# Small matmuls widened to 128 columns, weights prepared a stage ahead, and projections reordered, in a two-layer transformer with a mixture of experts

### Which function is being tuned?

```python
Q, K = _apply_rope(x @ Wq.T, cos, sin), _apply_rope(x @ Wk.T, cos, sin)     # layer 0, by heads
q = q / jnp.linalg.norm(q, axis=-1, keepdims=True).clip(1e-12) * qk_temp     # layer 1
k = k / jnp.linalg.norm(k, axis=-1, keepdims=True).clip(1e-12)
...
logits = xt @ gate_w
top_p, top_i = lax.top_k(softmax(logits), 2)
h = gelu(buf[e] @ w1[e] + b1[e]);  y = h @ w2[e] + b2[e] + gelu(buf[e] @ wd[e]) @ wu[e]
sh = gelu(xt @ sw1 + sb1) @ sw2 + sb2 + gelu(xt @ swd) @ swu
out = sum over the two choices of y[slot] * w + 0.2 * sh
```

### Which lines change?

It has four parts. Matmuls with 1, 8 or 20 columns get 128 or 120: the same few columns are repeated, and only the first copy is read. In the projections the norm has two buffers and centres two batches ahead, two result banks are used in turn where there were three, and the small matmuls are laid between the two halves of each product. The shared expert's weights are loaded and split during the rows stage. The weights of expert 0 are loaded during the shared stage and split in its last two batches, once the rows are sent, into memory that the rows held. The modulation also waits for its two halves of weights one by one.

```diff
+def repeated(x, times):
+    rows, n = x.shape
+    return x.rearrange("p (o n) -> p o n", o=1).broadcast_to([rows, times, n])
...
-                            mm = pe.matmul(ps_mod[:, l, m, :], wmod[:, l, c, m * P:(m + 1) * P],
-                                           cond_silu[:, l, c, :], start=(c == 0), stop=(c == DT - 1))
+                            mm = pe.matmul(ps_mod[:, l, m, :].rearrange("p (r b) -> p r b", b=B),
+                                           wmod[:, l, c, m * P:(m + 1) * P],
+                                           repeated(cond_silu[:, l, c, :], P // B), start=(c == 0), stop=(c == DT - 1))
...
-                mm = pe.matmul(self.ps_var[:, q:q + 1], self.sq[b % self.deep][:, c, q * P:(q + 1) * P], self.k.mean_of[:, 0:1],
+                mm = pe.matmul(self.ps_var[:, q, :], self.sq[b % self.deep][:, c, q * P:(q + 1) * P], self.k.mean_of[:, :],
...
-        ps_x = [ps(pre + f"ps_x{t}", [P, S]) for t in range(ROT)]
+        ps_x = [ps(pre + f"ps_x{w}", [P, S]) for w in range(2)]
...
-        norm = TokenNorm(k, pre + "ln", sb, ps, L.n, SA, CA, lambda b, c: h[b % 2][:, c, :], ones)
+        norm = TokenNorm(k, pre + "ln", sb, ps, L.n, SA, CA, lambda b, c: h[b % 2][:, c, :], ones, 2)
...
-                        mm = pe.matmul(ps_s[:, q, :], sq[t][0:r, q * P:(q + 1) * P], by_head[t][0:r, :],
+                        mm = pe.matmul(ps_s[:, q, 0:P // HEADS * HEADS].rearrange("p (r n) -> p r n", n=HEADS),
+                                       sq[t][0:r, q * P:(q + 1) * P], repeated(by_head[t][0:r, :], P // HEADS),
...
                 for b in range(B):
-                    product(b, 0)
-                    if b + 1 < B:
-                        norm.pe_var(pe, b + 1)
-                    product(b, 1)
-                    if b + 1 < B:
-                        norm.pe_wide(pe, b + 1)
...
+                    more, old = b + 1 < B, unit and b > 0
+                    product(b, 0, 0)
+                    if old:
+                        head_sums(b - 1, 2, range(QT))
+                    elif more:
+                        norm.pe_var(pe, b + 1, FRONT)
+                    product(b, 0, 1)
+                    if more:
+                        norm.pe_var(pe, b + 1, range(QT) if old else BACK)
                     if b + 2 < B:
                         norm.pe_mean(pe, b + 2)
                     if unit:
-                        head_sums(b, 1)
...
+                        head_sums(b, 0, FRONT)
+                    product(b, 1, 0)
                     if unit:
-                        head_sums(b, 2)
+                        head_sums(b, 0, BACK)
+                    if b > 0:
+                        turn_v(b - 1)
+                    product(b, 1, 1)
...
                 for b in range(B):
+                    more, old = b + 1 < B, unit and b > 0
                     turn(b, 0)
-                    if unit and b > 0:
+                    if old:
                         invert(b - 1)
-                    if b + 1 < B:
+                    if b + 2 < B:
+                        norm.dve_centre(dve, b + 2)
+                    if more:
                         norm.dve_diag(dve, b + 1)
...
     # rows stage
+                for dst, name in ((w1, "sw1"), (w2, "sw2")) + small:
+                    sp.dma_start(dst.ap(), ins[name]).then_inc(s_w, 16)
...
+                for n, (dst, src) in enumerate(((w1_2, w1[:, :, :]), (w2_2, w2[:, :, :]), (h2, h[:, :, batch(0)]))):
+                    pool.wait_ge(s_high, n + 1)
+                    pool.tensor_tensor(dst[1][:, :, :], src, dst[0][:, :, :].bitcast(FP32), ALU.subtract).then_inc(s_low, 1)
...
+                    if b in (1, 2, 3):
+                        dst, src = ((w1_2, w1[:, :, :]), (w2_2, w2[:, :, :]), (h2, h[:, :, batch(0)]))[b - 1]
+                        act.copy(dst[0][:, :, :], src).then_inc(s_high, 1)
...
     # shared stage
-                for dst, name in ((w1, "sw1"), (b1, "sb1"), (wd, "swd"), (w2, "sw2"), (wu, "swu"), (b2, "sb2")):
-                    sp.dma_start(dst.ap(), ins[name]).then_inc(s_w, 16)
...
+                for w, name in enumerate(("w1", "w2")):
+                    wait(sp, s_raw_low, 2 * w)
+                    sp.dma_start(raw[:, :], ins["exp_" + name][0:1].rearrange("o p a n -> p (o a n)")).then_inc(s_raw, 16)
...
+                for w in range(2):
+                    for q in range(2):
+                        pool.wait_ge(s_raw_high, 2 * w + q + 1)
+                        pool.tensor_tensor(piece(w, q, 1), raw_part(q), piece(w, q, 0).bitcast(FP32), ALU.subtract).then_inc(s_raw_low, 1)
...
+                act.wait_ge(s_send, 16 * TOP * TT)
...
                 for u in range(2):
+                    act.wait_ge(s_raw, 16 * (u + 1))
+                    for q in range(2):
+                        act.copy(piece(u, q, 0), raw_part(q)).then_inc(s_raw_high, 1)
                     one(B - 2 + u, u, u == 1)
...
     # expert stage
+                sp.sem_inc(s_w[0], 16 * WEIGHTS)
                 for u in range(2):
-                    load_weights(u, u)
                     load_rows(u, u)
+                load_weights(1, 1)
...
-                act.wait_ge(s_w[0], 16 * WEIGHTS)
-                high_small(0)
-                for piece in range(CHUNKS):
-                    high(0, piece)
+                act.sem_inc(s_small_high, SMALL)
+                act.sem_inc(s_w_high, CHUNKS)
```

More of the change, by code:

```diff
@@ L138, in phase_modulation @@
         mag = sb("mod_mag", [P, 2, DT, B])
-        ps_mod = ps("mod_ps", [P, 2, 6 * DT, B])
-        s_cond, s_wmod, s_const = k.sem("mod_cond_in"), k.sem("mod_wmod_in"), k.sem("mod_const_in")
+        ps_mod = ps("mod_ps", [P, 2, 6 * DT, P])
+        s_cond, s_const = k.sem("mod_cond_in"), k.sem("mod_const_in")
+        s_wmod = [k.sem(f"mod_wmod_in{l}") for l in range(2)]
         s_x, s_silu, s_mm = k.sem("x_in"), k.sem("mod_silu"), k.sem("mod_product")
@@ L305, in act_square, with pe_var @@
         act.activation(self.sq[w][:, :, :], self.xc[w][:, :, :], ACT.Square).then_inc(self.s_squared, 1)
[L307 to L310, removed]
+    def pe_var(self, pe, b, tiles=range(QT)):
+        if 0 in tiles:
+            pe.wait_ge(self.s_squared, b + 1)
+            wait(pe, self.s_std, b)
+        for q in tiles:
             for c in range(DT):
-                mm = pe.matmul(self.ps_var[:, q:q + 1], self.sq[b % self.deep][:, c, q * P:(q + 1) * P], self.k.mean_of[:, 0:1],
+                mm = pe.matmul(self.ps_var[:, q, :], self.sq[b % self.deep][:, c, q * P:(q + 1) * P], self.k.mean_of[:, :],
                                start=(c == 0), stop=(c == DT - 1))
-        mm.then_inc(self.s_var, 1)
+        if QT - 1 in tiles:
+            mm.then_inc(self.s_var, 1)
     def act_std(self, act, b):
@@ L457, in _, with product @@
             def _(pe):
[L458 to L468, removed]
+                FRONT, BACK = range(QT // 2), range(QT // 2, QT)
+                def product(b, t, c):
+                    m = ROT * b + t
+                    if c == 0:
+                        if t == 0:
+                            pe.wait_ge(norm.s_h, b + 1)
+                        wait(pe, s_free, m - 1)
+                        if t == 1:
+                            wait(pe, s_vT, b)
+                    lhs = wq[:, c, t * P:(t + 1) * P] if t < DT else wkv[:, c, :]
+                    mm = pe.matmul(ps_x[m % 2][:, :], lhs, h[b % 2][:, c, :], start=(c == 0), stop=(c == DT - 1))
+                    if c == DT - 1:
+                        mm.then_inc(s_prod, 1)
                 def turn_v(b):
@@ L475, in turn_v, with head_sums, spread @@
                     mm.then_inc(s_vtr, 1)
-                def head_sums(b, t):
+                def head_sums(b, t, tiles):
                     r = rows[t]
[L480 to L483, removed]
-                        mm = pe.matmul(ps_s[:, q, :], sq[t][0:r, q * P:(q + 1) * P], by_head[t][0:r, :],
+                    if 0 in tiles:
+                        pe.wait_ge(s_sq, ROT * b + t + 1)
+                        if t == 0:
+                            wait(pe, s_len, b)
+                    for q in tiles:
+                        mm = pe.matmul(ps_s[:, q, 0:P // HEADS * HEADS].rearrange("p (r n) -> p r n", n=HEADS),
+                                       sq[t][0:r, q * P:(q + 1) * P], repeated(by_head[t][0:r, :], P // HEADS),
                                        start=(t == 0 and q == 0), stop=(t == ROT - 1 and q == QT - 1))
-                    mm.then_inc(s_sum, 1)
-                def spread(b, t):
+                    if QT - 1 in tiles:
+                        mm.then_inc(s_sum, 1)
+                def spread(b, t, tiles):
                     r = rows[t]
-                    pe.wait_ge(s_uscale, ROT * b + t + 1)
-                    wait(pe, s_unit, ROT * b + t)
-                    for q in range(QT):
+                    if 0 in tiles:
+                        pe.wait_ge(s_uscale, ROT * b + t + 1)
```

(118 more changed lines are left out.)

112 lines of the change are left out of this document (58 added, 54 removed).

### Where does the old version spend its time?

How to read it: one execution, slowest core, us unless ns; L and a number is a source line. 1 busy time by engine, 2 the same in 40 slices (tenths; PEclk the granted TensorE clock), 3 DMA queues, 4 the chain that set the end, 5 groups by cost and what they waited for, 6 DMA issues and landing times. The chain is left out here.

```text
span 2708.0 us, 43742 instructions
## 1 busy us (share of the span) xinstructions
PE 2310.3 (85%) x16000; PEld 1491.2 (55%) x16000; DVE 1663.4 (61%) x2622; ACT 1205.3 (45%) x1731; POOL 865.4 (32%) x1226
## 2 busy tenths in 40 slices
PE   6758888888887799998995997878996999999952
PEld 4421221222121477775563765566775999999951
DVE  2768999999996533333763664553333666666634
ACT  1325888888887043442332333034542333333310
POOL 0441111111110022221443111006703666666556
PEclk9777999999999899999875999889997999999985
DMA  4452222222221200000233443430202222222124
GB/s 162 146 178 83 72 68 66 72 68 68 70 68 55 78 1 0 0 0 23 92 104 109 134 133 113 146 118 10 101 14 92 76 77 76 77 76 76 40 64 150
DMA packets 164917, 213.66 MB, mean 79 GB/s; under 512 B 24784, under 2 KB 123760, under 8 KB 161648
## 3 DMA queue, kind: packets, MB, share of 16 engines
q1 hardware_dynamic: 158576, 194.21, 22.1%
q0 software_dynamic: 6144, 16.79, 2.0%
HBM read 110.14 MB, written 99.61 MB: 77 GB/s over the span
## 5 line engine op out<-in xcount | busy, mean ns | idle before, releaser
L993 DVE TENSOR_REDUCE att_top<-att_ps_m 128x1 f32<-128x512 f32 x1024 | 635.6, 684 | 30.6 <-PE att_ps_m L903 29.5
L979 ACT ACTIVATE att_prob<-att_ps_s 128x1024 f32<-128x1024 f32 x512 | 502.9, 1024 | 94.1 <-PE att_ps_s L921 94.1
L903 PE MATMUL att_ps_m<-att_kx,att_qx 56*128 56x512 bf16 x1024 | 331.3, 393 | 87.4 <-DVE att_top L993 73.6
L921 PE MATMUL att_ps_s<-att_qx,att_kx 59*128 59x512 bf16 x1024 | 319.4, 387 | 2.1 <-ACT att_prob L979 1.8
L903 PEld LDWEIGHTS att_ps_m<-att_kx,att_qx 56*128 56x128 bf16 x1024 | 81.4, 93 | 421.8 <-DVE att_top L993 349.7
L2157 POOL TENSOR_TENSOR exp_hid_low<-exp_hid,exp_hid_high 128x256 fp32r<-128x256 f32 x320 | 245.5, 791 | 208.4 <-DVE exp_hid_high L2190 208.4
L933 PE MATMUL att_ps_o<-att_prob,att_v 128*32 128x512 f32 x2048 | 273.6, 606 | 0.8 <-ACT att_prob L979 0.5
L2190 DVE CAST exp_hid_high<-exp_hid 128x256 fp32r<-128x256 f32 x320 | 132.1, 424 | 135.5 <-ACT exp_hid L2120 133.8
L124 PE MATMUL exp_ps_h<-exp_x_low,exp_w_high 128*128 128x256 f32 x640 | 193.7, 303 | 2.8 <-POOL exp_w_low L2146 2.8
L2120 ACT ACTIVATE exp_hid<-exp_ps_h,exp_b 128x256 f32<-128x256 f32 x320 | 152.2, 476 | 87.7 <-PE exp_ps_h L126 80.2
L837 POOL TENSOR_TENSOR att_neg<-att_zero,att_top 128x16 f32<-128x16 f32 x64 | 14.2, 221 | 543.4 <-DVE att_top L993 543.4
(11 more groups left out here) (282 smaller groups left out, 5282.9 us busy)
## 6 DMA issues: line engine op xcount, KB each, us to landing
o_rows<-att_o SPq DMA_DIRECT2D x96, 256.0 KB, 2.2
exp_w<-in_exp_w SPq DMA_DIRECT2D x16, 1024.0 KB
att_qx<-q_parts SPq DMA_DIRECT2D x128, 112.0 KB
q_parts<-prj_parts SPq DMA_DIRECT2D x16, 768.0 KB, 3.6
att_qx<-q_parts SPq DMA_DIRECT2D x32, 384.0 KB
expert_rows<-row_zero SPq DMA_DIRECT2D x42, 256.0 KB, 3.0
exp_rows<-expert_rows SPq DMA_DIRECT2D x42, 256.0 KB
expert_out<-exp_y SPq DMA_DIRECT2D x40, 256.0 KB
```

The lines of the kernel that those rows point to most:

```text
L903: pe.matmul(bank(step)[:, :], qx[u][lo:lo + DOT, jj, q * P:(q + 1) * P], kx[u][lo:lo + DOT, :], start=True, stop=True).then_inc(s_unit, 1)
L921: mm = pe.matmul(ps_s[half][:, j % HALF, :], kx[u][lo:lo + FULL, kt * P:(kt + 1) * P], qx[u][lo:lo + FULL, j // TILES, :], start=True, sto ...
L979: act.activation(prob[:, kt % 2, HALF * half:HALF * (half + 1), :], ps_s[half][:, :, :], ACT.Exp, scale=SCALE).then_inc(s_prob, 1)
L993: dve.tensor_reduce(top[n % 2][:, col:col + 1], bank(("top", UNITS * n + m))[:, :], AX.X, ALU.max).then_inc(s_top, 1)
```

### What were the times without the change?

| | |
|---|---|
| median of 3 runs | 2711.55 us |
| profiled execution, its span | 2709.85 us, 2708.0 us |
| mean granted TensorE clock | 0.921 |
| TensorE busy | 2310.3 us (85%) |
| VectorE busy | 1663.4 us (61%) |
| ScalarE busy | 1205.3 us (45%) |
| GpSimd busy | 865.4 us (32%) |
| experts, 2100 to 2600 us: TensorE busy | 494.45 us of 500 |
| shared expert, 1840 to 2000 us: TensorE busy | 159.91 us of 160 |
| rows, 1690 to 1805 us: TensorE busy, clock | 104.82 us of 115, 0.87 |

### What did the forecast say?

TensorE was taken to bound layer 1 projections, row stage and feed-forward stages, with VectorE nearly as full in layer 0 projections; 18 + 12 + 13 + 6 - 3 = 46 us off 2711.55 gave about 2665 us, range 2630 to 2696.

### Faster or slower?

The edit saved 1.7% of the run time.

The changed kernel takes 2663.75 us (median of 4 runs, 2659.91 to 2669.9) against 2710.61 for the kernel before: a ratio of 0.9827, 95% interval 0.9803 to 0.9851. It is 1.7% faster, and 1 us from the predicted 2665.

The account below looks back on a forecast made before the run.

Parts of the forecast that it names:

- the width as a price with a part of layer 1's clock in return: Small matmuls: 304 ns a record with 128 columns against 246 with 1; widening brings back part of layer 1's clock.
- Width counted as nothing for the modulation and the row stage, its price hidden by weight loads: Modulation and row stage: weight loading hides most of the wider records' extra time, so nothing net is counted.
- 18 and 12 us from the two stage starts: Starts of shared expert and expert 0: weights prepared a stage earlier take off 18 and 12 us; barrier and first-block load stay.
- 3 us lost in the last shared batches to ScalarE's copies: Last two shared batches: ScalarE's copies for expert 0's weights come between their products and add 3 us.
- Layer 0, 6 us for centring two batches ahead: Layer 0 projections: centring two batches ahead removes one wait per batch, 6 us off of at most 24.
- Layer 1, 13 us off, half of 25 that full clock could give: Layer 1 projections: wider small matmuls between product halves bring back part of the 0.80 clock, 13 of 25 us off.

### Why was the prediction right in time and wrong in its terms?

- **Main cause.** The widened small matmuls, by the clock that TensorE then keeps. With the width undone and all else kept one run took 2757.79 us, where the change takes 2663.75, and 90 of these 94 us lie in four stretches that hold widened matmuls: modulation, both projections, row stage. The projections' clock was 0.72 and 0.80 there, against 0.98. With the width alone added to the kernel before one run took 2681.05. On top of the width the two stage starts give 32 us, less 5 that they cost the row stage, and the new order in layer 1 costs 26. The forecast had the width as a price with a part of layer 1's clock in return.
- **Width counted as nothing for the modulation and the row stage, its price hidden by weight loads: wrong for the modulation, and short in its reason for the row stage.** The modulation's 96 records with 8 columns took 20.2 us with weight loads of 333 ns, with 128 columns 12.0 us with loads of 192 ns. With 4.0 us from waiting for the halves of its weights one by one and 2.7 up to the first product, this early stretch gave 14.9 us (11.4 to 12.9 in three other kernels with the same early stages). In the row stage the price is indeed small, 7 ns a record, but the width also brings clock: alone it gave 5.0 us (68.7 to 63.7), and the preparation of the shared weights took them again (69.0). There a diagonal product of VectorE, 0.69 us when alone, takes 4.72 while GpSimd subtracts for 4.50, and TensorE waits 2.7 us for it; its matmuls wait 5.0 us in all for these products, and not at all with the width alone (timeline of the kernel after: start, us, engine):

```profile
1761.36 4.50 POOL L1655 TENSOR_TENSOR shr_w_low<-shr_w,shr_w_high 128x2048 fp32r<-128x2048 f32 x1 [26.91 <-ACT shr_w_high L1709]
...
1761.70 4.72 DVE L339 TENSOR_TENSOR row_ln_diag<-ident,row_ln_rstd 128x512 f32<-128x512 f32 x1
...
1766.47 1.13 PE L347 MATMUL row_ln_ps_wide<-row_ln_diag,row_ones 128*128 128x512 f32 x2 [2.74 <-DVE row_ln_diag L339]
```

  The Trainium skill, SBUF — State Buffer, section "Who interferes with whom", says that a VectorE instruction with two inputs in SBUF contends with a GpSimd instruction that reads SBUF, for a port pair that only one of them can hold. The trace agrees: the product ends at 1766.42 us, 0.56 us after the subtraction.
- **18 and 12 us from the two stage starts, by preparing their weights a stage ahead: right, on a condition that the forecast did not see.** Measured 18.2 and 14.1 us. But with the preparation moved and the matmuls left narrow the program gained only 7 us (2714.94 to 2708.03): TensorE fell to its lower clock in the row stage and stayed there, and the stage took 103.9 us instead of 68.7. The preparation paid only with the width. Why the clock stayed low is open: it had fallen by 1763 us, and the copies and subtractions of the weights began at 1779.
- **3 us lost in the last shared batches to ScalarE's copies: not so.** The shared expert takes 213.2 us against 212.9.
- **Layer 0, 6 us for centring two batches ahead: right way, wrong cause and size.** The kernel before already centred two batches ahead, at the end of VectorE's list for each batch; the change moves it up in that list. Layer 0 gave 16.7 us; the width alone gives 13.7 of them (157.7 us against 171.4), and the new order without the width made the stage longer (181.1). VectorE is now busy for 75.94 of 80 us.
- **Layer 1, 13 us off, half of 25 that full clock could give: wrong, the stage is 19.3 us longer.** The clock did come, 0.98 against 0.80. The step that failed took TensorE's busy time for the stage's limit. With the old order and wide matmuls a batch still takes 20.5 us (20.8 before), though no engine is full: TensorE is busy for 16.3 to 16.9 us of 20 and VectorE for at most 16.64. TensorE was busy at the low clock, but it was not what held the stage; that the hand-offs between the engines do is what is left. In three kernels with this order and width the stage took 170.8, 166.3 and 163.6 us against 174.0, so the width and its clock were worth 3 to 10 us there. The new order takes 22.7 us a batch, and about 6 of the 19.3 us lie ahead of the first batch's scales (46.5 us into the stage against 40.2): with only layer 1's order put back the program took 2637.87 us, 26 less than the change. The two result banks alone are not the cause (2636.37 us with the old order and two banks), nor the place of the head sums alone, the matmuls that add up the squares of each head (2660.95 us with them laid behind the next product, their wait for the squares cut from 33.4 to 9.8 us and other waits grown). Which of the other moved pieces holds it, the scales spread a third of a batch later, VectorE's scaling ahead of the third product, the second norm buffer, or several of them together, was not tried and stays open.
- **Not foreseen: the experts, 7.2 us shorter** (below).

The total came out 1 us from the forecast by luck, because these misses cancel: 14.9, 10.7, 7.2 and 5 us of gains that were not counted (modulation, layer 0, experts, expert start and late batches), against 32 us in layer 1 (13 forecast as gain, 19.3 measured as loss).

### What carries over to other kernels?

Look at what a stage with a granted clock under 1.00 does between its large matmuls: here small float32 matmuls of few columns cost up to half the clock for everything beside them, and repeating their columns up to 128 cost some 7 ns a record. Do that first, and move work between stages after it: with narrow matmuls the stage that took the work over stayed at the lower clock and lost 35 us, with wide ones 5. And before an order is changed for TensorE's sake, ask whether TensorE is full at the upper clock: where no engine is, the ring of waits between engines sets the time, and taking one wait out of it may only move it to the next, as the later head sums did here.

### What did the runs show of the hardware that was not expected?

- The clock can stay at its lower level while TensorE has almost no idle time: 0.50 from 1765 to 1845 us with TensorE busy for 79.16 of 80 us, in the row stage with narrow matmuls and the shared weights prepared there. In the 10 us around its fall (1755 to 1765 us) TensorE was busy for 9.08 and waited only for VectorE, 0.76 us at most. The Trainium skill, TensorE: Matmul & The Clock Gate, section "HAM oscillation — how this bites in real kernels", lays the fall to gaps in which TensorE waits for transfers. Here the stretch without gaps is the slow one, and the wide stage with 7.31 busy of 10 us keeps 1.00, so the measurement decides.
- The clock column can mislead at the start of a trace. Before, the stretch of the modulation reads 1.00:

```profile
20.00:30.00 10.00, 10.00 (x49) 10.00 (x48) 0.00 (x0) 0.00 (x0) 0.00 (x0) 1.00 0.01 2
```

  but its weight loads take 333 ns, the length that loads of this shape have where the column reads 0.50 (0.33 us at 1837 us of the same trace) and not the 190 to 192 ns of the stretches at 1.00 (1775 to 1795 us). The level is better read from the load's length there.
- The experts whose weights lie in the kept memory, where expert 0's are split early and then those of every second expert, run about 2% faster: 421 TensorE records in 50 us where the others have 414, expert by expert in turn, and a matmul that makes the expert's output takes 277 ns instead of 282 or 283. Kernel after, expert 4 (kept) and mostly expert 5:

```profile
2300.00:2350.00 50.00, 50.00 (x421) 49.24 (x420) 33.67 (x53) 19.79 (x42) 32.10 (x35) 1.00 0.25 87
2350.00:2400.00 50.00, 50.00 (x414) 49.31 (x412) 32.85 (x53) 21.02 (x45) 32.56 (x36) 1.00 0.27 92
```

  Four such experts of about 65 us each make, by estimate, some 5 of the 7.2 us. With only the weights prepared ahead and narrow matmuls it is the same, 421 or 422 records against 412 to 414, while the kernel before has 411 or 412 in every stretch that one expert fills; so it comes with the kept memory and not with the width. That the place in memory does it is an inference; it was not tried by itself.
